# A four-layer graph network: layer 2 propagates with one fp32 Gram matrix, and the host lays out the arrays

**Trace summary.** The page is one execution under the profiler, slowest core; times in us unless marked ns, Lnnn a source line. Parts: engine busy times, 40 slices in busy tenths (PEclk is TensorE's granted clock), DMA queues, the critical chain, the costliest instruction groups (busy, mean ns, idle before and its releaser), DMA issues.

```text
span 1723.7 us, 37111 instructions
## 1 busy us (share of the span) xinstructions
PE 1623.0 (94%) x11950; PEld 1529.5 (89%) x11950; DVE 1333.2 (77%) x4635; ACT 1298.8 (75%) x3792; POOL 1026.7 (60%) x1935
## 2 busy tenths in 40 slices
PE   3789999999999999999999999999999999999984
PEld 2689999999999999999999999999999999999974
DVE  3478888888888888888888888888788888878752
ACT  2368878877887887788788778878877887887762
POOL 0256666665666666566666656666665666666551
PEclk8699999999999999999999999999999999999996
DMA  3001000000000000000000000000000100000000
GB/s 119 10 19 32 18 31 30 24 21 30 30 15 30 30 24 21 30 30 15 30 30 24 21 30 30 15 30 30 24 21 30 30 15 30 30 24 14 13 13 13
DMA packets 56486, 45.96 MB, mean 27 GB/s; under 512 B 4473, under 2 KB 55807, under 8 KB 56449
## 3 DMA queue, kind: packets, MB, share of 16 engines
q1 hardware_dynamic: 56448, 45.51, 8.4%
HBM read 28.72 MB, written 16.78 MB: 26 GB/s over the span
## 4 chain that ended last, share of the span: by engine, by line
PE 74%; DVE 12%; ACT 9%; issue 3%; POOL 1%; SPq 0%; DMA 0%; POOLq 0%; DVEq 0%; ACTq 0%
PE psum L409 21%; PE psum L411 19%; PE psum L410 19%; PE psum L436 5%; ACT normed L681 4%; DVE zb_lo L887 3%; DVE deg_max L969 3%; DVE rT_lo L884 2%; ACT y_hi L660 2%; PE psum L406 2%; ACT rT_hi L660 2%; DVE deg L967 1%; PE psum L466 1%; PE psum L477 1%; PE psum L499 1%
## 5 line engine op out<-in xcount | busy, mean ns | idle before, releaser
L409 PE MATMUL psum<-wk_hi,h0T_hi 128*128 128x256 f32 (+1 forms) x768 | 224.6, 292 | 7.3 <-DVE h0T_lo L884 6.8
L411 PE MATMUL psum<-wk_hi,h0T_lo 128*128 128x256 f32 (+1 forms) x768 | 218.8, 285 | 0.0
L410 PE MATMUL psum<-wk_lo,h0T_hi 128*128 128x256 f32 (+1 forms) x768 | 217.9, 284 | 0.0
L1239 POOL TENSOR_TENSOR var_eps<-moments,eps_ln 128x2 f32<-128x2 f32 x256 | 50.0, 195 | 278.1 <-DVE moments L943 278.1
L782 ACT ACTIVATE r_dev<-r,r_nmean 128x128 f32<-128x128 f32 x512 | 198.0, 400 | 0.0
L1244 POOL TENSOR_TENSOR rstd<-var_eps,minus_half 128x2 f32<-128x2 f32 x256 | 178.2, 696 | 21.2 <-POOL var_eps L1239 2.4
L409 PE MATMUL psum<-w_hi,h3T_hi 128*128 128x256 f32 x512 | 158.6, 310 | 31.9 <-DVE zb_lo L887 28.3
L409 PEld LDWEIGHTS psum<-wk_hi,h0T_hi 128*128 128x128 f32 x768 | 146.6, 191 | 11.7 <-DVE h0T_lo L884 7.9
L409 PE MATMUL psum<-w_hi,rT_hi 128*128 128x256 f32 x512 | 153.9, 301 | 0.0
L410 PEld LDWEIGHTS psum<-wk_lo,h0T_hi 128*128 128x128 f32 x768 | 147.5, 192 | 2.9
L411 PEld LDWEIGHTS psum<-wk_hi,h0T_lo 128*128 128x128 f32 x768 | 147.3, 192 | 0.0
(11 more groups left out here) (205 smaller groups left out, 6444.0 us busy)
## 6 DMA issues: line engine op xcount, KB each, us to landing
x_in<-in_x SPq DMA_DIRECT2D x64, 256.0 KB, 2.7
out_x<-x SPq DMA_DIRECT2D x64, 256.0 KB, 2.2
a_in<-in_adj SPq DMA_DIRECT2D x64, 128.0 KB, 2.1
n_w<-in_L_gnn_W SPq DMA_DIRECT2D x2, 512.0 KB, 5.4
wk_f<-in_L_gnn_Wk SPq DMA_DIRECT2D x3, 256.0 KB, 5.5
v_sb<-in_L_gnn_W SPq DMA_DIRECT2D x1, 512.0 KB, 4.1
normed<-in_L_gnn_W_v SPq DMA_DIRECT2D x1, 256.0 KB, 6.1
normed<-in_L_gnn_Wv SPq DMA_DIRECT2D x1, 256.0 KB, 5.6
```

The costliest lines, as they stand in the source:

```text
L409: pe.matmul(dst, lh, rh, start=first, stop=False)
L410: pe.matmul(dst, lh, rl, start=False, stop=False)
L411: last = pe.matmul(dst, ll, rh, start=False, stop=n == len(terms) - 1)
```

**Timings so far.**

| what | before |
|---|---|
| median of 3 runs | 1721.81 us |
| profiled execution: its time, its span | 1725.46 us, 1723.7 us |
| TensorE matmul busy | 1623.0 us, 94%, 11950 instructions |
| TensorE weight load busy | 1529.5 us, 89% |
| VectorE busy | 1333.2 us, 77%, 4635 instructions |
| ScalarE busy | 1298.8 us, 75%, 3792 instructions |
| GpSimd busy | 1026.7 us, 60%, 1935 instructions |
| chain that ended last | TensorE 74%, VectorE 12%, ScalarE 9%, issue 3%, GpSimd 1% |
| mean DMA rate | 27 GB/s |

**Task.**

```python
# L0: attention hops
Xw = X @ Wv + bv; sj = Xw @ aw[:d, 0]; si = Xw @ aw[d:, 0]
e = leaky_relu(sj[:, None, :] + si[:, :, None] + ab[0], 0.2)
alpha = A * exp(e); T = alpha / (alpha.sum(-1, keepdims=True) + 1e-12)
for k in range(3):
    H = H + Xk @ Wk[k] + bk[k]; Xk = T @ Xk
return relu(H)
# L1: two hypergraph convolutions
def hypergraph_conv(x, adj, W, b):
    H = (adj != 0); w = adj's first row
    xw = x @ W.T
    Dn = H @ w;      Dn = where(Dn > 0, 1 / Dn, 0)
    Be = H.sum(1);   Be = where(Be > 0, 1 / Be, 0)
    return Dn * (H @ (Be * (H.T @ xw))) + b
h = relu(hypergraph_conv(x, adj, W1, b1)); h = layer_norm(h, gamma, beta)
return hypergraph_conv(h, adj, W2, b2) + x
# L2: weights from keys and neighbours
w = softmax(sum((q @ k.T) / 8 * adj, -1)); return w * v
# L3: neighbour mean
agg = (adj @ x) / max(adj.sum(-1), 1e-6); return relu(concat(x, agg) @ W.T)
```

**Modification.** The Gram product becomes `gm = H Be H^T`, symmetric and in plain fp32; it is neither turned nor split, and the products with it are single fp32 products. `Dn` is applied to what leaves PSUM: with `b1` in `r_scaled` (VectorE, ahead of ScalarE's relu) and in `sum2`; `beta W2` joins in `yp_whole`, and the bias product of `b1` goes. The mean of the keys is one fp32 product with a column of ones, from which the degrees are read. The adjacency also comes transposed from the host and is loaded twice (`pair_in`, and `aT_late` later). `r_squares` takes one instruction for a graph in place of four. The weights come turned; those of layers after the first are split between the first steps. The order of stages changes on all engines.

```diff
 def gram(s, k):
-            pe.matmul(gram_ps[:, g], inc_t[:, g], binc_hi[:, g], start=True, stop=False)
-            last = pe.matmul(gram_ps[:, g], inc_t[:, g], binc_lo[:, g], start=False, stop=True)
+            last = pe.matmul(gram_ps[:, g], inc_t[:, g], binc[:, g], start=True, stop=True)
-def turn_adj(s, k): ...
-def turn_pt(s, k):
+def turn_t(s, k):
-            pe.transpose(pT_ps[:, g], prop[:, s.slot(k, 2), g, 0:N], ident[:])
             last = pe.transpose(tT_ps[:, g], trans[:, g], ident[:])
 def propagate(s, k, g):
-            last = product(ph_ps[:, n * N:(n + 1) * N],
-                           [(h1_hi[:, g, cols], h1_lo[:, g, cols],
-                             ptT_hi[:, p2, 0, g], ptT_lo[:, p2, 0, g])])
+            last = pe.matmul(ph_ps[:, n * N:(n + 1) * N], h1[:, g, c * N:(c + 1) * N],
+                             gm[:, s.slot(k, UNROLL), g], start=True, stop=True)
 def conv1(s, k, g):
-        product(r_ps[g], times(ph, g, w1), B1).then_inc(r_ready[g], 1)
+        product(r_ps[g], times(ph, g, w1)).then_inc(r_ready[g], 1)
 def propagate2(s, k, g):
-        last = product(conv_ps[:, g], [(ptT_hi[:, p2, 0, g], ptT_lo[:, p2, 0, g],
-                                        yp_hi[:, g], yp_lo[:, g])])
+        last = pe.matmul(conv_ps[:, g], gm[:, s.slot(k, UNROLL), g], yp[:, g], start=True, stop=True)
 def mean_k(s, k, g):
-        pe.matmul(ak_ps[:, g], aT_hi[:, a4, g], k_parts[:, g], start=True, stop=False)
-        last = pe.matmul(ak_ps[:, g, 0], aT_lo[:, a4, g], k_parts[:, g, 0], start=False, stop=True)
+        last = pe.matmul(ak_ps[:, g], aT_late[:, a4, g], qk_sb[:, g, ATT:], start=True, stop=True)
 # ScalarE
+def gm_part(s, k):
+        copy(gm[:, s.slot(k, UNROLL)], gram_ps[:, :, 0:N]).then_inc(gm_done, 1)
 def r_relu(s, k, g):
-        act.wait_ge(r_ready[g], s.n(k))
-        nc.scalar.activation(r[:, g], r_ps[g], ACT.Relu, accum_out=r_sum[:, g:g + 1])
+        act.wait_ge(r_pre_done[g], s.n(k))
+        nc.scalar.activation(r[:, g], r_pre[:, g], ACT.Relu, accum_out=r_sum[:, g:g + 1])
 def r_squares(s, k):
-            for n in range(KH): ... Square of 128 columns, accum_out=r_part_ss[:, g, n:n + 1]
+            last = nc.scalar.activation(r_dev[:, g], r[:, g], ACT.Square,
+                                        bias=r_nmean[:, g:g + 1], scale=float(HID) ** -0.5,
+                                        accum_out=r_var[:, g:g + 1])
-def propagation, h1_part, yp_part
 # VectorE
+def r_scaled(s, k, g):
+        dve.wait_ge(r_ready[g], s.n(k))
+        dve.scalar_tensor_tensor(out=r_pre[:, g], in0=r_ps[g],
+                                 scalar=node_inv[:, s.slot(k, UNROLL), g], in1=b1_rows[:],
+                                 op0=ALU.mult, op1=ALU.add).then_inc(r_pre_done[g], 1)
+def yp_whole(s, k):
+            last = dve.scalar_tensor_tensor(out=yp[:, g], in0=yp_ps[:, g], scalar=r_rstd[:, g:g + 1],
+                                            in1=bw_all[:], op0=ALU.mult, op1=ALU.add)
 def sum2(s, k):
-        dve.tensor_tensor(x2[:, s.slot(k, 2)], conv_ps, xh[:, s.slot(k, 2)], ALU.add)
+            last = dve.scalar_tensor_tensor(out=x2[:, s.slot(k, 2), g], in0=conv_ps[:, g],
+                                            scalar=node_inv[:, s.slot(k, UNROLL), g],
+                                            in1=xh[:, s.slot(k, 2), g], op0=ALU.mult, op1=ALU.add)
 def degrees(s, k):
-        dve.tensor_reduce(deg[:], a_in[:, a4], AX_X, ALU.add).then_inc(deg_done, 1)
-        dve.tensor_scalar(deg_max[:, a4], deg[:], DEG_EPS, None, ALU.max)
+        dve.wait_ge(ak_ready, s.n(k))
+        dve.tensor_scalar(deg_max[:, d2], ak_ps[:, :, ATT:], DEG_EPS, None, ALU.max)
-def k_rest; einv_hi, einv_lo in edge_sizes
 # GpSimd: h1_rest, the low part of scaled_incidence, two operations of residual1 go
 # order of stages on VectorE
-norm_shift(s, 0, 1) behind h0T_rest; degrees(s, -1) between rT_rest(s, 0, 0) and zb_rest(s, 2)
+norm_shift(s, 0, 1) behind leaky(s, -1); degrees(s, 2) behind it; r_scaled(s, 0, 0),
+r_scaled(s, 0, 1) behind norm_shift(s, 2, 3); aT_rest(s, 1) between the two rT_rest
 # order of stages on TensorE
-conv2, score_rows, conv2, weight_rows, propagate x2, gram, propagate2, turn_adj, propagate2, conv1(1),
-turn_pt, turn_h0, turn_r(1), conv1(0), y1, turn_h3, y1, turn_r(0), zb x2, turn_h2, y0 x2, output, qkv
+conv2, gram, weight_rows, conv2, propagate x2, propagate2 x2, turn_t, turn_h0, conv1(0), conv1(1),
+y1, turn_h3, y1, turn_r(1), turn_r(0), zb x2, y0, turn_h2, y0, output, qkv
```

More of the change, by code:

```diff
@@ L34, with build_program @@
 UNROLL = 4
[L37 to L41, removed]
+def build_program(nc, pairs, wk_in, wv0_in, cols_in, w1_in, w2_in, wqkv_in, w3_in, bk_in, b1_in, b2_in, out):
+    G, N, D = 2, 128, 256
+    PAIRS = pairs.shape[0]
     KD = D // N
-    HID = l1_w1.shape[0]
+    HID = w1_in.shape[2]
     KH = HID // N
[L45 to L51, removed]
+    ATT = (wqkv_in.shape[2] - D) // 2
+    HOPS = wk_in.shape[2] // D
+    assert HID == 512 and HOPS == 3 and ATT == 64 and PAIRS % UNROLL == 0
     with ExitStack() as ctx:
@@ L78, in build_program @@
         bw_all = sb("bw_all", [N, D])
[L80 to L92, removed]
-        kappa1 = sb("kappa1", [N, 1])
[L94 to L104, removed]
+        bk_f = sb("bk_f", [N, D])
+        bk_r = sb("bk_r", [N, D], F32R)
+        b1_rows = sb("b1_rows", [N, HID])
+        cols = sb("cols", [N, 2 * KH + KD + 2 * KD + 1])
+        gamma_t, beta_t = cols[:, 0:KH], cols[:, KH:2 * KH]
+        bv_t = cols[:, 2 * KH:2 * KH + KD]
+        aw_t = cols[:, 2 * KH + KD:2 * KH + 3 * KD].rearrange("p (c h) -> p c h", h=2)
+        ab_t = cols[:, 2 * KH + 3 * KD:]
+        kappa1 = sb("kappa1", [N, 1])
+        wv0 = sb("wv0", [N, KD, D])
+        wk_f = sb("wk_f", [N, KD, HOPS * D + 2])
+        pair_in = sb("pair_in", [N, UNROLL, G * (D + 2 * N)])
+        aT_late = sb("aT_late", [N, UNROLL, G, N])
+        x_in = pair_in[:, :, 0:G * D].rearrange("p u (g d) -> p u g d", g=G)
+        a_in = pair_in[:, :, G * D:G * (D + N)].rearrange("p u (g n) -> p u g n", g=G)
+        aT_in = pair_in[:, :, G * (D + N):].rearrange("p u (g n) -> p u g n", g=G)
+        deg_max = sb("deg_max", [N, 2, G, 1])
+        deg_inv = sb("deg_inv", [N, 2, G, 1])
+        aT_hi, aT_lo = split("aT", [N, 2, G, N])
+        inc_t = sb("inc_t", [N, G, N])
         edge_cnt = sb("edge_cnt", [N, G])
@@ L178, in build_program @@
         x4 = sb("x4", [N, G, D])
[L181 to L188, removed]
+        w1_f = x2[:].rearrange("p s g d -> p (s g d)").rearrange("p (c h) -> p c h", c=KD)
+        w2_f = sb("w2_f", [N, KH, D])
+        w2g = sb("w2g", [N, KH, D])
+        wqkv_f = v_sb[:].rearrange("p s g d -> p (s g d)")[:, 0:KD * (2 * ATT + D)]\
+            .rearrange("p (c h) -> p c h", c=KD)
+        w3_f = x3[:].rearrange("p s g d -> p (s g) d")
         psum = ctx.enter_context(nc.psum_tensor("psum", [N, 8, 512], F32))
@@ L220, in build_program @@
         consts = sem("consts")
[L221 to L232, removed]
+        l0_loaded, w1_loaded, w2_loaded = sem("l0_loaded"), sem("w1_loaded"), sem("w2_loaded")
+        wqkv_loaded, w3_loaded, bias_loaded = sem("wqkv_loaded"), sem("w3_loaded"), sem("bias_loaded")
+        u_ready, u_copied, kappa_ready = sem("u_ready"), sem("u_copied"), sem("kappa_ready")
+        weights_hi, weights_done = sem("weights_hi"), sem("weights_done")
+        w2_scaled, bw_ready, bw_copied = sem("w2_scaled"), sem("bw_ready"), sem("bw_copied")
+        w2_mean_ready, w2_centred = sem("w2_mean_ready"), sem("w2_centred")
+        WK, BK, W1, W2, WQKV, W3 = range(1, 7)
         pair_loaded = [sem(f"pair_loaded{k}") for k in range(UNROLL)]
+        late_loaded = [sem(f"late_loaded{k}") for k in range(UNROLL)]
         stored = sem("stored")
@@ L340, in build_program, with steps @@
         FIRST_STEP, LAST_STEP = -3, PAIRS + 2
-        def steps(engine, step):
+        def steps(engine, step, before_step):
             for i in range(FIRST_STEP, UNROLL):
+                if i in before_step:
+                    before_step[i]()
                 step(Step(i, i % UNROLL))
@@ L348, in steps @@
                 counts = {c: engine.snap(turn * UNROLL + c) for c in range(-3, UNROLL + 4)}
-                turns = [engine.snap((turn + 1) * 32), engine.snap((turn + 2) * 32)]
+                turns = {t: engine.snap((turn + t + 1) * 16) for t in (-1, 0, 1)}
                 for u in range(UNROLL):
@@ L385, in _, with load_late @@
-            for pair in range(UNROLL):
-                load_pair(pair, pair)
+                sp.dma_start(pair_in[:, slot], pairs[pair]).then_inc(pair_loaded[slot], 16)
+            def load_late(slot, pair):
+                sp.dma_start(aT_late[:, slot], pairs[pair][:, G * (D + N):].rearrange("p (g n) -> p g n", g=G))\
+                  .then_inc(late_loaded[slot], 16)
+            load_pair(0, 0)
+            sp.dma_start(wv0[:], wv0_in).then_inc(l0_loaded, 16)
+            sp.dma_start(cols[:], cols_in).then_inc(l0_loaded, 16)
```

(179 more changed lines are left out.)

478 lines of the change are left out of this document (182 added, 296 removed).

**Estimate beforehand.** TensorE was taken to bound the kernel. Gains of 1.5 to 2.1 us in 64 steps (95 to 135 us) and 20 us from the prologue, with some taken off for new waits, gave 1605 us, range 1545 to 1685 us.

**After the run.** Change in run time: -3.4%.

The changed kernel takes 1664.13 us (median of 4 runs, 1662.49 to 1665.37) beside 1721.7 us (1721.13 to 1723.12) of the kernel before: a ratio of 0.9664 with a 95% interval of 0.9647 to 0.9681. It is faster, by 57.6 us.

What follows compares the result with a forecast made beforehand.

Steps and rivals of the forecast that it cites:

- the sum of what goes on in the loop: Whole loop: products TensorE no longer issues, less those added, plus the vanished wait, over 64 steps: 95 to 135 us.
- new waits between engines inside a step: Later VectorE work ahead of relu and layer norm: waits of 0.5 us a step would cost 32 us.
- TensorE bounds the kernel: Between 60 and 1660 us TensorE is busy for 1563 of 1600 us, so its products set the step.
- 4.3 us a step are removed: Split propagation, Gram products, second propagation, transposes 2.98 us; bias products 0.65; propagation-matrix transposes 0.2; split mean of keys 0.5.
- Plain fp32 products add 2.6 to 3.2 us: Per step, two products of 256 columns at 0.43 to 0.54 us and eight of about 128 at half.
- The wait of 0.39 us for `zb_lo` goes: TensorE's wait each step was expected to vanish, as degree operations leave VectorE's queue ahead of it.
- predicted 1.5 to 2.1 us: Gain per step: net 1.1 to 1.7 us of TensorE products, together with the vanished `zb_lo` wait.
- 20 us from the prologue: First 60 us: no weight transposes, and later layers' weights prepared while pairs already run, give 20 us back.
- The strongest way to the other side: Longer VectorE-ScalarE hand-offs leave TensorE waiting over 2.5 us a step; kernel takes 1745 us; 0.09 chance of slower.

**Why the prediction was right in its direction and wrong in its size.**

**Main cause.** The change made a normal step 1.48 us shorter (25.16 to 23.68 us) because TensorE, which bounds the step, has fewer products to issue, and it lost 54.6 us of that again at the turns of the hardware loop: VectorE's loop came to lie so that VectorE loads its instructions anew at each of 13 turns and stands still twice, for 2.2 us each time, with the start of one 8 KB instruction packet in each of these 26 stretches. With twelve tiny memsets ahead of the loop, which move it by twelve instructions and change nothing else, the changed kernel took 1612.5 us in place of 1664.13 us; with the loop of the kernel before moved by 235 memsets, that kernel rose from 1723.72 to 1780.31 us.

**The step that failed** is the sum of what goes on in the loop: it multiplied the gain of one step by 64 and set against it only new waits between engines inside a step. A cost of the turn was no term of it: it was put at nothing, and it measured 54.6 us. The gain is 57.6 us where 117 us were forecast. With the loop moved by twelve instructions the kernel took 1612.5 us, close to the forecast of 1605 us. Some of that closeness is luck, for errors in the terms below cancel: two removed products were priced too high, and the wait that goes was priced too low.

Point by point:

- *TensorE bounds the kernel.* Right for the normal step, before and after; at the turns of the changed kernel VectorE held it up. With one removed part put back, two products of 512 columns of zeros a step, the changed kernel with its loop moved by twelve instructions took 27.5 us more, 0.45 us a step.
- *4.3 us a step are removed.* Slightly too much, about 4.0 us. The two bias products, put back as zeros, cost 0.45 us and not the 0.65 us that was read as the distance from them to the next product. Of the difference, 0.1 us is what the first split product behind transpositions takes, and in the changed kernel the first hidden product stands there and pays it; the other 0.1 us no run explains. The split mean of the keys took 0.36 us (its start to that of the next product) and not 0.5 us.
- *Plain fp32 products add 2.6 to 3.2 us.* Right at the lower end: 0.88 us for the first propagation at 0.22 us a product, 0.44 us for the Gram products, 0.96 us for the second propagation and 0.31 us for the mean of the keys are 2.6 us. What such a product is worth depends on its width. At 128 columns an fp32 product took 0.22 us and a split one 0.11 us, so one fp32 product costs as much as two split ones: it won where it replaced three (the first propagation) and won nothing on TensorE where it replaced two (the Gram product, 0.44 us beside 0.45 us). At 256 columns it took 0.43 us beside 0.12 us, more than the three split products that it replaced. The Trainium skill, page "FP8 and Floating Point Precision", section "TensorE Precision Notes", counts four passes for true fp32. The 3.6 times of 256 columns come near that; the 2 times of 128 columns do not, and there the measurement decides.
- *The wait of 0.39 us for `zb_lo` goes.* Right, and with it 0.11 us by which the product behind that wait was late for the next (0.23 in place of 0.12 us). But another wait came: the second propagation now waits 0.42 us a step for `yp`, which stands behind other work in VectorE's queue. The prediction had allowed 0.5 us for such waits. So the step gained 4.0 - 2.6 + 0.50 - 0.42 = 1.48 us, just under the low end of the predicted 1.5 to 2.1 us, which did not yet hold the new waits.
- *20 us from the prologue.* Right: TensorE's first transposition of the transition matrix came 24.9 us earlier, and the first three steps, in which later weights are prepared, gave 3.8 us back: 21 us in all.
- *The strongest way to the other side* (hand-offs of over 2.5 us a step) did not come about in normal steps. VectorE did hold TensorE up, but for want of instructions, and only at turns.

**How 4.3 us of VectorE's standing still became 4.2 us of TensorE a turn.** At the turn shown TensorE waited 0.58 us for `h0T_lo` and 2.04 us for `s_sb`, and with slower starts behind these waits it was 3.2 us late. Behind the second wait its granted clock was 0.57 for four microseconds, products started 0.21 us apart in place of 0.12 us, and 1.4 us more were lost at the lower clock (1.2 GHz); 0.35 us came back, as the wait for `yp` shrank. Most of the loss is the waits and not the clock: the three turns at which the clock stayed at 1.00 still lost 3.6 us each, beside 4.4 us at the ten others.

**What the place of the loop does.** The packets that begin in the stretches hold 8.2 KB each (0.67 MB / 82). In the changed kernel five begin from one branch of VectorE to the next, at every turn; the third begins within a few instructions of VectorE's entering the second piece of its loop, and the last two begin 127 to 130 VectorE instructions apart. So a piece is read as 128 instructions. The numbers fit four pieces that stay, one of them loaded ahead: this is argued from the counts. Counted from the boundary that the two stretches show just behind the loop's first operation, the 328 instructions of the changed loop begin 2 to 3 instructions ahead of it and lie in four pieces; moved by 12 they lie in three, and no packet begins from 240 to 1450 us. The five packets are the four pieces and the one behind them. Moved by 80 the loop lies in four again, but its second piece is some 50 instructions away at the jump, and the packet for it begins 5 to 6 instructions behind the jump at nearly every turn, ahead of its need: one stretch a turn, 82 packets and 1629.11 us were measured. The Trainium skill, page "Runtime: NRT & Kernel Launch", section "Instruction fetch mechanics", says that a taken branch to a page outside the window waits for that page to be loaded; the stretch ahead of the loop's first operation agrees. The same section gives pages of 16 KiB, two of which are held; by that the loop moved by 80 would have lain in two pages and had no stretch, so here the measurement decides for the smaller piece. That VectorE is the engine that reloads is seen in three ways: moving its loop alone takes the packets away, they keep step with its instructions, and neither TensorE nor ScalarE nor GpSimd has idle time without a releaser in the changed kernel between 60 and 1600 us.

**What to carry to other kernels.**

When steps of a hardware loop are timed, look at the distances between equal instructions over the whole run, not at one step: a loss once per turn shows as one long distance in four, as idle time that nothing released on one engine, and as a larger count of instruction packets. A change that only adds or drops instructions ahead of a loop can move that loop into or out of such a loss, by 50 us here, so before a rewrite is judged (or a gain is believed) shift the loop by a few small instructions once. And price an fp32 product against the split by starts of instructions, at its own width: here it paid at 128 columns, where it replaced three products by the price of two, and not at 256 columns, where it cost more than the three (0.43 us beside 0.35 us). At either width it took the splitting of its operands off the other engines.

**What the runs showed of the hardware that was not expected.**

- VectorE's loop of 328 instructions ran without a stretch when moved by 12 instructions (17 packets on the small instruction queue, none of them from 240 to 1450 us), with two of about 2.1 us a turn where it was (82 packets), and with one when moved by 80 (82 packets). The kernel before, 324 instructions in its loop, got 4.6 us a turn when moved by 235 instructions (85 packets).
- Behind TensorE's waits of 0.58 and 2.04 us at a turn its granted clock was 0.57 in the next 4 us, 1.00 in the stretch before and 1.00 again behind it. At three of 13 turns, with waits of 0.8 to 0.9 us and 1.9 to 2.0 us, it did not fall; what decides that, no run shows.
- The first split product behind transpositions takes 0.1 us longer (0.33 to 0.34 us to the next start at 512 columns, beside 0.23 us), so the order of stages has a price on TensorE too.
- An fp32 product costs two split products at 128 columns (0.22 beside 0.11 us) and 3.6 at 256 columns (0.43 beside 0.12 us).
